# Attention with its factor b in the feature split and p by max alone; batch 0 and the adjacency are the first loads, then the weight tiles

## The chip, the cores and the metric

The kernel runs on the eight cores of one Trainium2 chip. Each core has a tensor engine (TensorE, PE in the profile), a vector engine (VectorE, DVE), a scalar engine (ScalarE, ACT), GpSimd (POOL) and a queue that issues its DMAs (SyncE, SP). Every core works on four of the 32 batches, on its own. The metric is the device time of the slowest core in microseconds (us).

## What is computed

Two layers over x of shape (32, 256, 512), each on a normalised and rectified input, each added to x. The first is an attention over the 512 columns whose scores come from one number per column (q and k); the second mixes the 256 rows by two kinds of similarity, masked by the adjacency.

```python
h = relu(layernorm(x))                        # over the 512 columns
q, k = einsum('c,bcn->bn', wq, h), einsum('c,bcn->bn', wk, h)
s = leaky_relu(q[:, None, :] + k[:, :, None], 0.01)
agg = einsum('bcn,bmn->bcm', h, softmax(s, axis=-1))
x = x + relu(einsum('oc,bcm->bom', adj, agg) + bm[None, :, None])
h = relu(layernorm(x))
z_l, z_g, v = h @ W_lang.T, h @ W_grav.T, h @ W_V.T
# K_l: cosines of z_l, K_g: exp(-distance of z_g); each times adj,
# without the diagonal, and divided by its row sum
K = w_l * K_l + (1 - w_l) * K_g
x = x + (K @ v) @ W_O.T
```

## The kernel before

Every matrix product is done with operands split in two float32r parts, hi and lo, as three matmuls (hi hi, hi lo, lo hi: `three`). A hi part is a rounding copy, by ScalarE as a rule, a lo part a subtraction, by VectorE or GpSimd. The rows that the product writes are in one of eight PSUM banks, which a table of numbers gives to each.

For each of the four batches n of a core the first layer goes: `stats`, `moments`, `norm_terms` (VectorE) and `norm_scale` (GpSimd) give the mean and the inverse deviation; `h_make` and `h_high` (ScalarE) and `h_low` (GpSimd) make h; `adj_h` (24 matmuls, 258 columns wide) multiplies it by the transposed adjacency with wq and wk as two more columns, `ae`. The result, one bank for each 128 columns j, is split by `ha_high` and `ha_low`; its last two columns are q and k (`qk_take`). `q_tops`, `q_row` and `q_maximum` give the greatest q, `arguments` gives q less that and k_pos = max(k + greatest q, 0). Because leaky_relu's exponential is a maximum of two, the unnormalised attention is p = max(v b, a) with a = exp(q_less), b = exp(0.01 q_less), one number per row, and v = exp(-0.99 k_pos), one per column. `columns` takes the exponentials, `v_turn` transposes v in one matmul, `v_spread` writes it to all rows by four shuffles, and `p_make` writes p_f, four tiles of 128x512 a batch. `p_high` (ScalarE) rounds p_f to p_hi, `p_low` subtracts (VectorE for three tiles, GpSimd for the fourth) into a ring of six. `attend` multiplies ha by p (12 matmuls, 512 wide, for each half o), `p_total` (GpSimd) adds the four tiles for the denominators, which `total`, `z_total`, `z_column` and `rz_to_row` turn into a row; `over_z`, `relu_bias` and `residual` finish x.

W_O and W_V are first multiplied with each other: `wov_half` (16 tiles of three matmuls) once W_V (named z_hi, z_lo in its staging) and W_O (v_hi, v_lo) have been loaded and split. The second layer follows: h2 is made, transposed (`h2_transpose`), multiplied into v (`v_block`) and z (`z_block`, LANG and GRAV, two batches at a time, 12 matmuls of 512 each), then come the similarity matrices (`gram`, `other_half`), their masks and sums, `k_transpose`, and the mixing `mix`.

The order of the work on each engine is written out by hand as a list of calls, with semaphores between engines. In each call of a product the last arguments name what frees its bank. TensorE starts with 41 filler transposes (`warm`), and nine more stand ahead of `rz_to_row(1)`. The loads are one queue on SyncE, in the order of its calls; x of batches 2 and 3 waits until W_O, staged in the same memory, is split.

Of the kernel before, what the change touches and what calls it, by code (L numbers as in the profile page):

```python
# [7 lines left out]
def adjacency_two_layer_kernel(nc: bass.Bass, x, adj, adj_ext, bm_t, w_v, w_o_t, w_lang_t, w_grav_t,  # L8
# [19 lines left out]
    RING = 6  # L28
    V, O, LANG, GRAV = 0, 1, 2, 3

    with ExitStack() as ctx:
# [83 lines left out]
        vt_bank = {0: bank[2], 1: bank[7], 2: bank[5], 3: bank[6]}
        num_bank = {(0, 0): bank[6], (0, 1): bank[2], (1, 0): bank[3], (1, 1): bank[0], (2, 0): bank[2],
                    (2, 1): bank[6], (3, 0): bank[4], (3, 1): bank[2]}
        tt_bank = {0: bank[6], 1: bank[7], 2: bank[3], 3: bank[2]}
        rz_bank = {0: bank[0], 1: bank[6], 2: bank[6], 3: bank[2]}
        ht_bank = {0: bank[6], 1: bank[2], 2: bank[7], 3: bank[3], 4: bank[7], 5: bank[6], 6: bank[0], 7: bank[7]}  # L120
        z_bank = {(LANG, 0, 0): bank[3], (GRAV, 0, 0): bank[3], (LANG, 0, 1): bank[6], (GRAV, 0, 1): bank[5],
                  (LANG, 0, 2): bank[6], (GRAV, 0, 2): bank[4], (LANG, 0, 3): bank[2], (GRAV, 0, 3): bank[1],
                  (LANG, 1, 0): bank[5], (GRAV, 1, 0): bank[7], (LANG, 1, 1): bank[2], (GRAV, 1, 1): bank[5],
                  (LANG, 1, 2): bank[1], (GRAV, 1, 2): bank[1], (LANG, 1, 3): bank[2], (GRAV, 1, 3): bank[6]}
# [1379 lines left out]
```

## Time and profile before

| | us |
|---|---|
| median of 3 runs | 185.54 (185.37 to 185.84) |
| span of the profiled execution, slowest core | 184.0 |
| spans of the eight cores | 181.7 to 184.0 |
| TensorE busy | 167.7 (91%) |
| VectorE busy | 135.6 (74%) |
| ScalarE busy | 82.2 (45%) |
| GpSimd busy | 59.9 (33%) |

The profiled execution is one of its own; its span, from the first to the last instruction of core 0, is what the trace measures. A busy time is the time in which at least one instruction of the engine runs. A matmul's own time overlaps that of the next, so the time from start to start is its price in a row of them.

### The profile page before, as it was taken

The numbers are of one execution on the slowest core, as the hardware profiler recorded it, in microseconds if no ns is written. First come the engines' busy times: TensorE is split into PE (matmuls) and PEld (weight loads), VectorE is DVE, ScalarE is ACT, GpSimd is POOL, SyncE is SP. The second block draws the span as 40 slices with busy tenths as digits, with TensorE's granted clock in tenths as the row PEclk, the third lists the DMA queues.
The fourth block names the chain that finished last, engine by engine and source line by source line (L and its number), as shares of the span: only waits on it lengthen the run. The fifth ranks groups of instructions, "written<-read, shape, count | busy, mean of one in ns | idle before, by whom it ended". The sixth has DMA issues, their size and how long they took to land.

```text
span 184.0 us, 2770 instructions; the slowest of 8 cores (181.7 to 184.0 us)
## 1 busy us (share of the span) xinstructions
PE 167.7 (91%) x888; PEld 142.3 (77%) x888; DVE 135.6 (74%) x362; ACT 82.2 (45%) x162; POOL 59.9 (33%) x61
## 2 busy tenths in 40 slices
PE   6963997996789499999999999999999999999993
PEld 6953786775669478887888888989888989988883
DVE  1819799999999999898992451664558768787643
ACT  2439485958706735655313115541134651325410
POOL 1219489995928975001930010110000002000000
PEclk9998799998799969999999999999999999999999
DMA  6598693000000000000000000000000001031014
GB/s 136 154 321 300 231 227 119 0 2 0 0 4 2 0 0 2 4 0 0 0 0 4 0 0 0 0 5 0 2 0 4 0 0 57 0 118 59 0 57 171
DMA packets 5614, 9.09 MB, mean 49 GB/s; under 512 B 864, under 2 KB 1632, under 8 KB 5600
## 3 DMA queue, kind: packets, MB, share of 16 engines
q1 hardware_dynamic: 5600, 8.92, 15.6%
q8 instruction: 7, 0.11, 0.2%
q14 instruction: 7, 0.06, 0.1%
HBM read 6.82 MB, written 2.10 MB: 48 GB/s over the span
## 4 chain that ended last, share of the span: by engine, by line
PE 68%; DVE 20%; DMA 5%; issue 4%; SPq 2%; DVEq 0%
PE bank L663 18%; PE bank L665 18%; PE bank L664 17%; DMA x_res<-x_dram 5%; PE bank L773 4%; PE bank L774 4%; DVE p_f L1070 4%; DVE p_lo L959 3%; DVE bn L991 2%; PE bank L786 2%; DVE x_res L1100 2%; PE bank L738 1%; DVE ha_lo L959 1%; DVE v_lo L959 1%; DVE v_row L1061 1%
## 5 line engine op out<-in xcount | busy, mean ns | idle before, releaser
L1111 DVE SCALAR_TENSOR_TENSOR z_lo<-z_hi,bank 128x512 fp32r<-128x512 f32 x16 | 10.6, 682 | 10.9 <-ACT z_hi L475 10.8
L991 DVE BATCH_NORM_STATS2 bn<-x_res 128x6 f32<-128x512 f32 x16 | 10.7, 685 | 7.8 <-DMA x_res<-x_dram 7.7
L475 ACT ACTIVATE z_hi<-bank 128x512 fp32r<-128x512 f32 x16 | 9.1, 598 | 16.0 <-PE bank L665 9.9
L277 POOL TENSOR_TENSOR rstd<-var,minus_half 128x2 f32<-128x2 f32 x7 | 5.1, 729 | 33.6 <-DVE var L1001 33.6
L1070 DVE TENSOR_SCALAR p_f<-v_row,col_b,col_a 128x512 f32<-128x512 f32 x16 | 15.8, 1026 | 0.1
L773 PE MATMUL bank<-z_hi 128*128 128x256 f32 x64 | 15.8, 286 | 0.0
L663 PE MATMUL bank<-wov_hi,ht_hi 128*128 128x512 f32 x32 | 13.5, 423 | 2.4 <-DVE ht_lo L959 2.4
L315 POOL TENSOR_TENSOR r_norm<-sq_lm,minus_half 128x2 f32<-128x2 f32 x4 | 2.7, 692 | 39.7 <-DVE sq_lm L1129 39.7
L774 PE MATMUL bank<-z_hi,z_lo 128*128 128x256 f32 x64 | 15.6, 282 | 0.0
L959 DVE TENSOR_TENSOR p_lo<-p_f,p_hi 128x512 fp32r<-128x512 f32 x12 | 14.2, 1202 | 0.2 <-issue 0.2
L663 PE MATMUL bank<-p_hi,ha_hi 128*128 128x512 f32 x32 | 13.2, 412 | 1.2 <-DVE p_lo L959 1.2
L665 PE MATMUL bank<-wov_hi,ht_lo 128*128 128x512 f32 x32 | 13.2, 412 | 0.0
L663 PE MATMUL bank<-ae_hi,h_hi 128*128 128x258 f32 x32 | 10.5, 327 | 2.9 <-DVE wov_lo L959 1.2
L664 PE MATMUL bank<-wov_lo,ht_hi 128*128 128x512 f32 x32 | 13.1, 409 | 0.0
L663 PE MATMUL bank<-ht_hi,lang_hi 128*128 128x512 f32 x32 | 13.0, 406 | 0.0
L663 PE MATMUL bank<-ht_hi,grav_hi 128*128 128x512 f32 x32 | 12.9, 403 | 0.0
L664 PE MATMUL bank<-ht_lo,grav_hi 128*128 128x512 f32 x32 | 12.6, 395 | 0.0
L665 PE MATMUL bank<-ht_hi,grav_lo 128*128 128x512 f32 x32 | 12.6, 395 | 0.0
L664 PE MATMUL bank<-ht_lo,lang_hi 128*128 128x512 f32 x32 | 12.6, 395 | 0.0
L665 PE MATMUL bank<-ht_hi,lang_lo 128*128 128x512 f32 x32 | 12.6, 395 | 0.0
L665 PE MATMUL bank<-p_hi,ha_lo 128*128 128x512 f32 x32 | 12.6, 393 | 0.0
L664 PE MATMUL bank<-p_lo,ha_hi 128*128 128x512 f32 x32 | 12.5, 391 | 0.0
(146 smaller groups left out, 480.1 us busy)
## 6 DMA issues: line engine op xcount, KB each, us to landing
x_res<-x_dram SPq DMA_DIRECT2D x8, 256.0 KB, 5.0
out_dram<-x_res SPq DMA_DIRECT2D x7, 256.0 KB, 2.1
x_res<-w_o_t_dram SPq DMA_DIRECT2D x2, 512.0 KB, 7.0
k_both<-w_v_dram SPq DMA_DIRECT2D x2, 512.0 KB, 8.8
h<-w_lang_t_dram SPq DMA_DIRECT2D x2, 512.0 KB, 8.0
k_both<-w_grav_t_dram SPq DMA_DIRECT2D x2, 512.0 KB, 6.1
y<-adj_ext_dram SPq DMA_DIRECT2D x1, 258.0 KB, 4.9
adjz<-adj_dram SPq DMA_DIRECT2D x1, 256.0 KB, 8.6
```

The lines of the kernel that those rows point to most:

```text
L277: pool.tensor_tensor(rstd[:, layer, n], var[:, layer, n], minus_half[:], ALU.pow).then_inc(s_rstd[layer], 1)
L475: act.activation(z_hi[:, e], z_bank[kind, i, e][:], ACT.Copy, scale=0.5).then_inc(s_zhi[kind], 1)
L663: pe.matmul(o, a_hi, b_hi, start=first, stop=False)
L664: pe.matmul(o, a_hi, b_lo, start=False, stop=False)
L665: return pe.matmul(o, a_lo, b_hi, start=False, stop=last)
L773: pe.matmul(o, z_hi[:, e, m], z_hi[:, e, own], start=e == 0, stop=False)
L774: mm = pe.matmul(o, z_lo[:, e, m], z_hi[:, e, own], start=False, stop=e == NB - 1)
L786: mm = pe.transpose(gt_bank[kind, n][:, t * C + u * 128:t * C + (u + 1) * 128], k_both[:, kind - LANG, n % 2, u, t * 128:(t + 1) * 128], i ...
L959: return dve.tensor_tensor(o, f, hi.bitcast(fp32), ALU.subtract)
L991: dve.bn_stats(bn[:, layer, n, t], x_res[:, n, t]).then_inc(s_bn[layer], 1)
L1070: dve.tensor_scalar(p_f[:, j], v_row[:], col_b[:, n, j:j + 1], col_a[:, n, j:j + 1], ALU.mult, ALU.max).then_inc(s_pf, 1)
L1111: dve.scalar_tensor_tensor(out=z_lo[:, e], in0=z_hi[:, e].bitcast(fp32), scalar=-2.0, in1=z_bank[kind, i, e][:], op0=ALU.mult, op1=ALU.add ...
```

## The change

It does three things, and writes the order of the whole program anew.

First, p is factored: p = b max(v, c) with c = exp(0.99 q_less). The factor b goes into the features (`ha_high` scales by it while it rounds, `ha_low` likewise), and p' = max(v, c) is made in its two parts straight from PSUM: `p_high` is now VectorE's, a maximum that rounds, `p_low` a maximum and a subtraction in one. There is no p_f. v comes as a row by `k_row`, four transposes of k_pos instead of one of v, after which `v_exp` takes the exponential of the bank twice, to v_row in SBUF (for GpSimd) and in place (for VectorE). GpSimd sums b max(v, c) itself: `p_first` and three `p_add`, seven instructions a batch in the place of four. The ring has eight tiles, two whole batches.

Second, the loads: after x of batch 0 and `ae` come V and O by tiles of 128 rows in turns (eight loads instead of four of twice the size), and the bias and the two scalars are last. `wov_half` becomes `wov_part`, one k tile at a time.

Third, `over_z` and `relu_bias` work in place in PSUM, `residual` reads PSUM, and `first_terms` loses its negated mean. The nine filler transposes are gone, the first 41 stay.

```diff
+                act.activation(ha_hi[:, n % 2, j], ha_bank[n, j][:, 0:C], ACT.Copy, scale=col_b[:, n, j:j + 1]
+                               ).then_inc(s_hahi, 1)
...
+            def v_exp(n):
+                act.wait_ge(s_kr, n + 1)
...
+                act.activation(v_row[:, n % 2], kr_bank[n][:], ACT.Exp, scale=SLOPE - 1.0).then_inc(s_vrow, 1)
+                act.activation(kr_bank[n][:], kr_bank[n][:], ACT.Exp, scale=SLOPE - 1.0).then_inc(s_vexp, 1)
...
+            def k_row(n, *free):
+                ready(*free)
+                pe.wait_ge(s_arg, n + 1)
+                pe.wait_ge(s_ident, 2)
+                for j in range(NB):
+                    mm = column_to_row(kr_bank[n][:, j * 128:(j + 1) * 128], k_pos[:, n, j:j + 1])
+                mm.then_inc(s_kr, 1)
...
-                dve.tensor_scalar(p_f[:, j], v_row[:], col_b[:, n, j:j + 1], col_a[:, n, j:j + 1],
-                                  ALU.mult, ALU.max).then_inc(s_pf, 1)
+            def p_high(n, j):
...
+                dve.tensor_scalar(p_hi[:, c % RING], kr_bank[n][:], col_c[:, n, j:j + 1], None, ALU.max
+                                  ).then_inc(s_phi, 1)
...
+                dve.scalar_tensor_tensor(out=p_lo[:, c % RING], in0=kr_bank[n][:], scalar=col_c[:, n, j:j + 1],
+                                         in1=p_hi[:, c % RING].bitcast(fp32), op0=ALU.max, op1=ALU.subtract
+                                         ).then_inc(s_plo, 1)
...
+            def p_add(n, j):
+                pool.tensor_scalar(p_term[:, j % 2], v_row[:, n % 2], col_c[:, n, j:j + 1], col_b[:, n, j:j + 1],
+                                   ALU.max, ALU.mult).then_inc(s_part, 1)
+                pool.wait_ge(s_part, (2 * NB - 1) * n + 2 * j)
+                pool.tensor_tensor(p_sum[:], p_sum[:], p_term[:, j % 2], ALU.add).then_inc(s_part, 1)
...
-                dve.tensor_tensor(y[:, o], num_bank[n, o][:], rz_row[:, n % 2], ALU.mult).then_inc(s_yn, 1)
+                dve.tensor_tensor(num_bank[n, o][:], num_bank[n, o][:], rz_row[:, n % 2], ALU.mult).then_inc(s_yn, 1)
...
+            def wov_part(d, k, *free):
+                ready(*free)
+                pe.wait_ge(s_wlo[V], k + 1)
+                pe.wait_ge(s_wlo[O], k + 1)
```

The order, at three places. SyncE's loads before, from the start to the last of V (x_res<-w_o_t_dram is O, k_both<-w_v_dram is V):

```order
L196 DMA x_res<-x_dram 128x512 x2
L199 DMA y<-adj_ext_dram 128x2x258
L202 DMA bm_col<-bm_t_dram 128x2
L215 DMA x_res<-w_o_t_dram 128x2x512
L208 DMA gate<-gate_logit_dram 128x1
L209 DMA sig<-log_sigma_dram 128x1
L215 DMA k_both<-w_v_dram 128x2x512
L196 DMA x_res<-x_dram 128x512
L215 DMA k_both<-w_v_dram 128x2x512
```

and the same stretch of its queue after:

```order
L194 DMA x_res<-x_dram 128x512 x2
L197 DMA ae_f<-adj_ext_dram 128x2x258
L213 DMA k_both<-w_v_dram 128x512
L213 DMA x_res<-w_o_t_dram 128x512
L213 DMA k_both<-w_v_dram 128x512
L213 DMA x_res<-w_o_t_dram 128x512
```

The three small loads have left the front, and V and O come in halves of the former pieces.

VectorE at p of batch 0, before (v_lo<-x_res,v_hi is a low part of W_O):

```order
L1061 STREAM_SHUFFLE v_row<-bank 128x128 x4
L1070 TENSOR_SCALAR p_f<-v_row,col_b,col_a 128x512 x3
L991 BN_STATS bn<-x_res 128x6
L1070 TENSOR_SCALAR p_f<-v_row,col_b,col_a 128x512
L959 TENSOR_TENSOR wov_lo<-bank,wov_hi 128x512
L959 TENSOR_TENSOR p_lo<-p_f,p_hi 128x512
```

and after, with what stands ahead of it:

```order
L1046 SCALAR_TENSOR_TENSOR ha_lo<-bank,col_b,ha_hi 128x256
L970 TENSOR_TENSOR v_lo<-x_res,v_hi 128x512
L1072 TENSOR_SCALAR p_hi<-bank,col_c 128x512 x4
L1078 SCALAR_TENSOR_TENSOR p_lo<-bank,col_c,p_hi 128x512
L1002 BN_STATS bn<-x_res 128x6 x2
L970 TENSOR_TENSOR wov_lo<-bank,wov_hi 128x512 x2
```

The last low part of W_O now stands right ahead of the four p_hi; shuffles and p_f are gone.

GpSimd after the split of V, before (rstd and nmr are norm_scale, adjz the adjacency's mask):

```order
L325 TENSOR_TENSOR z_lo<-k_both,z_hi 128x512
L294 TENSOR_TENSOR h_lo<-h,h_hi 128x512 x2
L306 TENSOR_TENSOR p_sum<-p_f 128x512
L310 TENSOR_TENSOR p_sum<-p_sum,p_f 128x512 x2
L288 TENSOR_TENSOR p_lo<-p_f,p_hi 128x512
```

and after:

```order
L319 TENSOR_TENSOR z_lo<-k_both,z_hi 128x512 x4
L279 TENSOR_TENSOR rstd<-var,minus_half 128x2
L282 TENSOR_TENSOR nmr<-nmean,rstd 128x2
L296 TENSOR_SCALAR p_sum<-v_row,col_c,col_b 128x512
L301 TENSOR_SCALAR p_term<-v_row,col_c,col_b 128x512
L304 TENSOR_TENSOR p_sum<-p_sum,p_term 128x512
L288 TENSOR_TENSOR h_lo<-h,h_hi 128x512 x2
L301 TENSOR_SCALAR p_term<-v_row,col_c,col_b 128x512
L304 TENSOR_TENSOR p_sum<-p_sum,p_term 128x512
```

The sum of batch 0 is split around the low parts of h of batch 1, with seven instructions in the place of three and a p_lo.

## Rows read from the trace of the kernel before

**Rows 1.** cores: span and mean granted clock.

```profile
core 0: 184.0 us, clock 0.972
```

**Rows 2.** stretches: length, busy PE, PEld, DVE, ACT, POOL, granted clock, DMA share, GB/s.

```profile
8.78:24.00 15.22, 10.71 (x52) 8.83 (x51) 10.02 (x32) 8.96 (x22) 8.04 (x8) 0.89 0.84 275
24.00:68.40 44.40, 37.05 (x193) 30.62 (x193) 44.13 (x97) 27.85 (x57) 36.55 (x30) 0.92 0.12 31
68.40:181.20 112.80, 112.77 (x606) 95.78 (x605) 76.90 (x222) 42.29 (x80) 13.24 (x15) 1.00 0.04 15
```

**Rows 3.** TensorE in order of time: start us, us, what.

```profile
9.94 0.28 PE L664 MATMUL bank<-ae_lo,h_hi 128*128 128x258 f32 x1
10.06 0.28 PE L665 MATMUL bank<-ae_hi,h_lo 128*128 128x258 f32 x1
...
18.01 0.63 PE L664 MATMUL bank<-v_lo,z_hi 128*128 128x512 f32 x1
18.43 0.63 PE L665 MATMUL bank<-v_hi,z_lo 128*128 128x512 f32 x1
...
21.18 0.39 PE L663 MATMUL bank<-v_hi,z_hi 128*128 128x512 f32 x1
21.41 0.40 PE L664 MATMUL bank<-v_lo,z_hi 128*128 128x512 f32 x1
...
35.32 0.47 PE L663 MATMUL bank<-p_hi,ha_hi 128*128 128x512 f32 x1
```

**Rows 4.** what TensorE waited for: us in total, times, longest.

```profile
PE bank L663 <- DVE v_lo L959: 4.5, 1, 4.5
...
PE bank L702 <- ACT col_b L421: 0.2, 1, 0.2
```

**Rows 5.** in order of time, ScalarE and GpSimd at the first weights.

```profile
12.30 1.15 ACT L372 ACTIVATE z_hi<-k_both 128x512 fp32r<-128x512 f32 x2 [3.84 <-DMA k_both<-w_v_dram]
...
13.01 1.27 POOL L325 TENSOR_TENSOR z_lo<-k_both,z_hi 128x512 fp32r<-128x512 f32 x1 [6.08 <-ACT z_hi L372]
```

**Rows 6.** stretches of 1 us while the loads come in, columns as in rows 2.

```profile
8.00:9.00 1.00, 1.00 (x11) 0.92 (x10) 1.00 (x2) 0.46 (x1) 0.00 (x0) 1.00 0.12 17
...
10.00:11.00 1.00, 1.00 (x10) 1.00 (x10) 0.00 (x0) 0.00 (x0) 0.00 (x0) 1.00 1.02 375
```

**Rows 7.** VectorE by line from 24.0 to 68.4 us: busy us, mean ns, idle before.

```profile
L1070 DVE TENSOR_SCALAR p_f<-v_row,col_b,col_a 128x512 f32<-128x512 f32 x12 | 12.8, 1105 | 0.0
...
L1100 DVE TENSOR_TENSOR x_res<-x_res,y 128x512 f32<-128x512 f32 x4 | 5.9, 1496 | 0.0
...
L959 DVE TENSOR_TENSOR wov_lo<-bank,wov_hi 128x512 fp32r<-128x512 f32 x4 | 2.6, 680 | 0.0
```

**Rows 8.** VectorE in order of time: start us, us, what.

```profile
37.27 1.10 DVE L1000 TENSOR_SCALAR nmean<-mv 128x2 f32<-128x2 f32 x1
...
85.75 0.55 DVE L1070 TENSOR_SCALAR p_f<-v_row,col_b,col_a 128x512 f32<-128x512 f32 x1
...
94.84 0.68 DVE L1111 SCALAR_TENSOR_TENSOR z_lo<-z_hi,bank 128x512 fp32r<-128x512 f32 x1
...
138.70 0.69 DVE L1168 TENSOR_TENSOR k_both<-bank,k_both 128x512 f32<-128x512 f32 x1 [1.56 <-PE bank L786]
...
144.17 1.69 DVE L1206 SCALAR_TENSOR_TENSOR k_both<-k_both,coef 128x256 f32<-128x256 f32 x4 [0.32 <-ACT k_both L513]
```

**Rows 9.** GpSimd by line, the whole span.

```profile
L288 POOL TENSOR_TENSOR p_lo<-p_f,p_hi 128x512 fp32r<-128x512 f32 x4 | 6.5, 1627 | 1.8 <-ACT p_hi L372 1.8
...
L325 POOL TENSOR_TENSOR lang_lo<-h,lang_hi 128x512 fp32r<-128x512 f32 x4 | 5.1, 1290 | 0.0
...
L320 POOL TENSOR_SCALAR_AFFINE_SELECT adjz<-adjz 128x512 f32<-128x512 f32 x1 | 0.6, 627 | 0.0
```

**Rows 10.** the chain that ended last, two of its pieces.

```profile
138.23 0.87 PE bank L786 x8
...
148.53 0.87 PE bank L802 x8
```

More of the change, by code:

```diff
@@ L115, in adjacency_two_layer_kernel @@
[L115 to L124, printed above, removed]
@@ new lines, in _ @@
+            wov_part(1, 3)
+            wov_part(2, 0, s_halo, 2)
+            wov_part(2, 1)
+            wov_part(2, 2)
+            wov_part(3, 0, s_halo, 1)
+            wov_part(2, 3)
+            adj_h(1, 0)
+            adj_h(1, 1, s_ovlo, 2)
+            adj_h(1, 2, s_halo, 3)
+            adj_h(1, 3, s_ovlo, 1)
+            wov_part(3, 1)
+            q_row(1, s_ovlo, 3)
+            wov_part(3, 2)
+            wov_part(3, 3)
+            k_row(1, s_halo, 4)
+            total(0, s_qmax, 2)
@@ new lines, in _ @@
+            attend(0, 0, s_plo, 4)
+            adj_h(2, 0, s_zsum, 1)
+            adj_h(2, 1, s_halo, 5)
+            adj_h(2, 2, s_halo, 7)
+            rz_to_row(0, s_halo, 6)
+            adj_h(2, 3, s_ovlo, 4)
+            attend(0, 1, s_halo, 8)
+            q_row(2, s_rz, 1)
+            total(1, s_plo, 8)
+            attend(1, 0, s_qmax, 3)
+            k_row(2, s_halo, 10)
+            adj_h(3, 0, s_halo, 9)
+            adj_h(3, 1, s_halo, 11)
+            adj_h(3, 2, s_x1[1], 1)
+            adj_h(3, 3, s_x1[0], 1)
@@ new lines, in _ @@
+            rz_to_row(1, s_zsum, 2)
+            q_row(3, s_halo, 12)
+            attend(1, 1, s_rz, 2)
+            attend(2, 0, s_qmax, 4)
+            h2_transpose(0, 0, s_halo, 13)
+            attend(2, 1, s_plo, 12)
+            h2_transpose(0, 1, s_x1[1], 2)
+            k_row(3, s_x1[0], 2)
+            v_block(0, 0, s_htlo, 1)
+            total(2, s_htlo, 2)
+            h2_transpose(1, 0, s_halo, 16)
+            h2_transpose(1, 1, s_halo, 15)
+            v_block(0, 1, s_halo, 14)
@@ new lines, in _ @@
+            z_block(GRAV, 0, 2, s_zlo[GRAV], 1)
+            z_block(GRAV, 0, 3, s_zlo[GRAV], 2)
+            other_half(LANG, 0, s_zlo[GRAV], 3)
+            v_block(0, 2, s_glc, 2)
+            v_block(0, 3, s_x1[1], 4)
+            other_half(LANG, 1, s_vlo, 2)
+            h2_transpose(2, 0, s_vlo, 1)
+            h2_transpose(2, 1, s_zlo[GRAV], 4)
+            gram(GRAV, 0, s_x1[0], 4)
+            h2_transpose(3, 0, s_htlo, 6)
+            h2_transpose(3, 1, s_htlo, 5)
+            gram(GRAV, 1, s_rz, 4)
@@ new lines, in _ @@
+            k_transpose(0, s_vlo, 4)
+            gram(LANG, 3, s_dist, 1)
+            k_transpose(1, s_ktlo, 1)
+            z_block(GRAV, 1, 3, s_ls, 1)
+            mix(0, 0, s_glc, 4)
+            other_half(LANG, 2, s_zlo[GRAV], 7)
+            other_half(LANG, 3, s_zlo[GRAV], 8)
+            gram(GRAV, 2, s_zlo[GRAV], 6)
+            gram(GRAV, 3, s_ls, 3)
+            norm_row(2, s_ggc, 3)
+            v_block(1, 0, s_glc, 3)
+            other_half(GRAV, 2, s_kn, 6)
+            norm_row(3, s_out, 1)
@@ L1284, in _ @@
             ha_low(1, 0)
             ha_low(1, 1)
[L1286 to L1291 removed]
+            ha_low(1, 2)
             p_low(1, 0)
[L1293 to L1296 removed]
             qk_take(2, 0)
```

811 lines of the change are left out of this document (368 added, 443 removed).

## The prediction

> **What bounds the kernel now.** I read the cores first: core 0 is the slowest with 184.0 us of span [rows 1]; the median of the runs, 185.54, lies 1.5 above that span, so the profiled execution stands for them. Then the busy times by stretch [rows 2]. From 68.4 us to 181.2 us TensorE is busy 112.77 of 112.80 us at a granted clock of 1.00: that stretch is as long as its matmuls, and only fewer matmuls would shorten it. Before it TensorE is neither full nor always at full clock (0.89 and 0.92), while VectorE is busy 44.13 of 44.40 us from 24.0 to 68.4, and GpSimd 36.55. So the front is bound by the loads until the first weight product and by VectorE after it, and the rest by TensorE.
>
> How much is to be had: the front's matmuls cost, start to start at full clock, 0.12 us (258 wide) and 0.23 us (512 wide) [rows 3]; a transpose I take at 0.109, an eighth of the 0.87 us of eight [rows 10]. Between 8.8 and 68.4 us there are 96 of 258 wide (11.4 us), 48 weight products (11.1), 48 of attention (11.1), 11 of the first value block (2.6) and 30 transposes (3.3): 39.5 us of work in 59.6, so 20.1 us are lost. The eight waits of TensorE after its start add to 11.7 us, led by the 4.5 us until the first weight product [rows 4]; matmuls at half clock (1.2 GHz instead of 2.4), 0.42 us start to start at 18 us [rows 3], cost about 4.2 (busy time times the missing share of the clock [rows 2]); nine filler transposes 1.0; the rest is short gaps at each restart. **The change cannot gain more than these 20.1 us**.
>
> **Part 1, the loads.** The first weight rounding starts at 12.30 us, waiting for its load, and GpSimd's low part at 13.01 [rows 5]. The queue moves only 17 GB/s between 8 and 9 us, 375 between 10 and 11 [rows 6]: this hole stands where the one-element scalars and the bias column are in the queue, ahead of the 512 KB tiles. After, they are last, and the tiles of V and O are 256 KB each and alternate. 2.8 MB (x of batch 0, the extended adjacency, all of V and O) at about 350 GB/s land by about 13 us instead of 14.5 or later, and the first pair by 8 to 8.5. ScalarE rounds O and V 0 by 9.7 us, GpSimd's first low part takes 1.3 to 1.5 more: 11.1. The adjacency products end at 11.9 as before (same data, same 24 matmuls), so the weight products start at 12.5 instead of 16.65, and with TensorE not idle the half-clock time behind that wait goes too. The last low part of O is VectorE's, behind two ha_low: 16.7 us; six parts and k_row fill TensorE until then (12.5 + 6 x 0.7 + 0.45 = 17.1). Nothing waits. The weight products and adj_h of batch 1 end at 25.3 us.
>
> **Part 2, p.** Removed on VectorE: 16 p_f and 12 p_lo, in the front at 1.10 us each, both from SBUF, plus four shuffles a batch (0.2 us apart, 0.85 a batch). Added: 16 p_hi and 16 p_lo, both read from PSUM. wov_lo is the nearest row (PSUM and SBUF in): 0.68 in the same stretch in which GpSimd is busy 36.55 of 44.40 us [rows 2, 7]. z_lo is the nearest scalar_tensor_tensor, 0.68 too, but without GpSimd beside it [rows 8]. Such rows start 0.60 apart back to back, since the end of one overlaps the next. The ends are 0.60 and, if GpSimd holds these too, the 1.10 of p_f; I take 0.60. The uncontended p_f would be cheaper, and speaks against the change: where GpSimd stands idle one takes 0.55 us [rows 8]. The Trainium skill (VectorE: DVE Perf Modes, "Why PSUM operands drop a tier") says that a float32 operand in PSUM is processed at one element a cycle, where one from SBUF could go at two; by that alone p_hi would be a loss of 0.1 us each, but the row of 1.10 us says that the fast form isn't had beside GpSimd. Per batch: before 4 x 1.10 + 3 x 1.10 + 0.85 = 8.6; after 8 x 0.60 = 4.8. The residual falls from 1.50 to about 0.65, since it now reads PSUM [rows 7]: 1.7 a batch. So VectorE loses about 5.5 us a batch, 16 us over the three in the front, and no longer decides.
>
> ScalarE loses 16 p_hi copies and gets 8 exponentials of 512 (from PSUM, 0.60 each as wov_hi); it has room. TensorE gets four transposes a batch for one: 12 more, **+1.3 us**, all on the path, since TensorE is full. Scaling by b rides along in ha_high and ha_low at no cost in instructions.
>
> **Part 3, GpSimd.** Per batch it did three additions and one p_lo; now it does four tensor_scalar and three additions. A two-input operation is 1.29 us in lang_lo and 1.63 in p_lo, the least and the most stretched of its groups [rows 9]. No trace row shows a tensor_scalar of 512 there. Ends: 0.63 us (affine_select, one input, same width) and 1.63 [rows 9]. I take 0.8, near the one-input row. The Trainium skill (GPSIMD Engine Reference, "4.1 Engine selection") calls one-input work roughly line-rate and two-input work about twice as slow as VectorE's; by the cycle count of its section 3.1 an estimate of 0.44 us plus dispatch would follow, which would leave the sum as it is. Up to total(2), the transposes that wait for batch 2's sum, GpSimd has 24 two-input and 12 one-input operations: 24 x 1.29 + 12 x 0.8 + 4.2 for small ones + 9.7 start + 1.5 waits = 56 us. TensorE reaches total(2) at 59.5.
>
> **The walk.** Taking each engine in order with these lengths: attend(0,0) starts at 28.8 us (35.3 before [rows 3]; held by total(0), p_low(0,3) at 28.5), attend(0,1) 35.0, total(1) 38.3 (GpSimd 38.3, VectorE 38.1, TensorE 37.8: a tie), attend(1,0) 38.8, adj_h of batch 3 from 42.2 (GpSimd's h_low), attend(1,1) 46.8 (a wait of 1 us for q of batch 3), attend(2,1) 53.0, first v_block 56.7, total(2) 59.5, first z_block 63.8. By 63.8 TensorE has done 50.9 us of work in 55.0: 4.1 lost instead of 20.1. From there it has work in hand and I leave the rest as long as it is.
>
> A walk has no jitter. I add: three times VectorE's small operation held by GpSimd (nmean at 37.27: 1.10 us, 0.9 more than its like [rows 8]), 2.6; one half-clock spell, 1.4; restart gaps 1.5. Lost: 4.1 + 5.5 = 9.6. **Span = 184.0 - (20.1 - 9.6) + 1.3 = 174.8; with the 1.5 us between span and median: 176.3.**
>
> **Rivals.** (a) *The walk as it is*: 184.0 - 16.0 + 1.3 + 1.5 = 170.8. For it: PSUM rows do not stretch beside GpSimd. Against: ties at total(0), total(1) and total(2), any of which can slip. 0.12.
> (b) *GpSimd becomes the bound.* With tensor_scalar as dear as an addition, 36 x 1.35 + 15.4 = 64.0 against 59.5: +4.5, 180.8. For: its share in the front is already 0.82. 0.18.
> (c) *The weights come no earlier*, the hole not being the scalars': the first product at 15.5, +3.0 and the half clock behind it 1.6: 180.9. 0.08.
> (d) *The dense stretch opens.* k_transpose(0) has 8.6 us of cover behind other_half(GRAV) after, 9.4 before (from 139.1 to 148.53), and VectorE's chain there (7.2 us in the trace, from 138.7 to 145.9 [rows 8, 10]) gets two v_low more, 8.4. A slip costs 1 to 3 us: 178. 0.07.
> (e) *Slower.* One mechanism: GpSimd stretched by VectorE as before, all 36 operations up to total(2) at 1.75: 63 + 15.4 = 78.4, 18.9 behind TensorE: 189.7. It ends slower from a mean of 1.63 us on ((59.5 + 14.7 - 15.4) / 36). Its p_lo had just that [rows 9], but beside VectorE work in SBUF that goes away. 0.06.
> (f) *VectorE and TensorE gain nothing*, as p_hi and p_lo from PSUM take 1.1 too: then VectorE holds the front as before, 185. 0.04.
>
> **The numbers.** Forecast 0.45 for 173.5 to 179, most likely 176.3. The range from 171 to 182.5 leaves out half of (a), a little of (b) and (c), (e) and (f). A measurement of this kernel tells apart about 0.3%. Faster by more than that 0.90, within it 0.03, slower 0.07.
>
> **What would show it.** First weight product near 12.5 us and no half clock before 25; p_hi and p_lo near 0.65 us with GpSimd busy; tensor_scalar on GpSimd near 0.8; attend(0,0) near 29 and the start of the unbroken busy stretch some 10 us earlier in work done; VectorE with idle time in the front; the later stretch at 1.00. Wrong would make it: GpSimd as the releaser of total(1) or total(2), waits after 70 us, or a half clock that lasts.

## The result, and the profile after

| | before | after |
|---|---|---|
| median, us | 185.84 (185.37 to 187.01, 5 runs) | 193.31 (193.19 to 204.15, 5 runs) |
| ratio to before | | 1.042 (95% interval 1.038 to 1.047) |
| span of the profiled execution, slowest core | 184.0 | 191.6 (188.4 to 191.6) |
| VectorE, GpSimd busy | 135.6, 59.9 | 121.8, 83.2 |

One execution in the chip's slower state, 204.15 us, widens the range; the ratio leaves it out. The change costs 4.2%, where the forecast was 176.3 us, a gain. The same stretches as [rows 2], of core 5, the slowest after (length, busy PE, PEld, DVE, ACT, POOL, granted clock, DMA share, GB/s):

```profile
8.78:24.00 15.22, 11.32 (x61) 9.18 (x62) 13.81 (x28) 11.27 (x23) 10.12 (x8) 1.00 0.81 235
24.00:68.40 44.40, 34.85 (x178) 28.79 (x177) 32.83 (x87) 22.68 (x49) 41.39 (x33) 0.88 0.14 41
68.40:181.20 112.80, 108.97 (x577) 91.90 (x576) 67.11 (x201) 40.74 (x77) 29.65 (x26) 0.97 0.02 6
```

From 24 to 68.4 us VectorE has fallen from 44.13 to 32.83 us, as intended, and GpSimd has risen from 36.55 to 41.39 of 44.40. TensorE does less work than before and at a lower clock, and the last stretch is no longer full. GpSimd by line, columns as in [rows 9]:

```profile
L301 POOL TENSOR_SCALAR p_term<-v_row,col_c,col_b 128x512 f32<-128x512 f32 x12 | 24.9, 2072 | 0.0
L304 POOL TENSOR_TENSOR p_sum<-p_sum,p_term 128x512 f32<-128x512 f32 x12 | 15.4, 1282 | 1.0
L296 POOL TENSOR_SCALAR p_sum<-v_row,col_c,col_b 128x512 f32<-128x512 f32 x4 | 8.3, 2074 | 1.7 <-ACT v_row L431 1.7
L319 POOL TENSOR_TENSOR lang_lo<-h,lang_hi 128x512 fp32r<-128x512 f32 x4 | 5.1, 1291 | 0.0
```

A tensor_scalar with two operations takes 2.07 us, against the 0.8 that I took and the 1.63 that I gave as its upper end. The chain of work that ended last shows what it does (start us, us, what):

```profile
35.31 1.26 POOL p_sum L304
...
37.79 2.07 POOL p_sum L296
39.87 1.26 POOL h_lo L288
41.12 2.07 POOL p_term L301
...
45.50 2.06 POOL p_term L301
47.64 1.27 POOL p_sum L304
48.90 2.05 POOL p_term L301
51.04 1.27 POOL p_sum L304
52.45 1.09 PE bank L726 x4
```

The chain enters GpSimd at 19.9 us and leaves it at 52.3, and it runs through GpSimd again from 62.6 to 78.1, over the sum of batch 2. GpSimd starts the sum of batch 1 when that of batch 0 is done, and total(1), the four transposes of L726, starts at 52.45. Then what TensorE waited for (us in total, times, longest), and TensorE at that place (start us, us, what, idle before):

```profile
PE bank L726 <- POOL p_sum L304: 8.6, 3, 4.6
PE bank L655 <- POOL h_lo L288: 2.3, 2, 1.7
...
PE bank L740 <- ACT h L456: 1.9, 1, 1.9
```

```profile
52.45 1.09 PE L726 MATMUL bank<-ident,p_sum 128*128 128x128 f32 x4 [4.59 <-POOL p_sum L304]
...
53.76 0.63 PE L656 MATMUL bank<-p_lo,ha_hi 128*128 128x512 f32 x1
54.19 0.63 PE L657 MATMUL bank<-p_hi,ha_lo 128*128 128x512 f32 x1
...
77.32 0.63 PE L726 MATMUL bank<-ident,p_sum 128*128 128x128 f32 x4 [1.96 <-POOL p_sum L304]
```

The wait costs twice. Behind it the matmuls come 0.43 us apart instead of 0.23, the pitch of the half clock (1.2 GHz) of [rows 3]. On core 5 this happened behind all three waits for a sum (2.1, 4.6 and 2.0 us; same columns as the stretches above):

```profile
36.50:41.00 4.50, 4.28 (x14) 3.49 (x15) 3.59 (x9) 4.50 (x11) 4.50 (x4) 0.62 0.01 2
...
52.40:58.00 5.60, 5.55 (x16) 4.58 (x17) 3.66 (x7) 0.00 (x0) 5.60 (x5) 0.53 0.02 4
...
80.00:85.00 5.00, 5.00 (x17) 4.23 (x17) 2.49 (x4) 2.66 (x5) 3.32 (x3) 0.50 0.00 0
```

Busy time times the missing share of the clock gives 1.6, 2.6 and 2.5 us, 6.7 together. On core 0, whose first wait for a sum was 0.7 us, the clock from 34 to 42 us stayed at 1.00, and only the other two waits had a slow spell behind them. The third spell has a hidden releaser: TensorE waited for h of L456, which is h2_make(1) on ScalarE; that waited for norm_scale(1,1), which stands behind the seven instructions of batch 2's sum on GpSimd (its rstd at 77.17).

VectorE from 24.0 to 68.4 us, columns as in [rows 7]:

```profile
L1078 DVE SCALAR_TENSOR_TENSOR p_lo<-bank,col_c,p_hi 128x512 fp32r<-128x512 f32 x12 | 8.6, 739 | 0.0
L1072 DVE TENSOR_SCALAR p_hi<-bank,col_c 128x512 fp32r<-128x512 f32 x8 | 5.8, 739 | 0.0
...
L1101 DVE TENSOR_TENSOR x_res<-bank,x_res 128x512 f32<-128x512 f32 x2 | 1.4, 680 | 0.0
```

With GpSimd busy 93% of the stretch, p_hi and p_lo, which read PSUM, take 0.74 us, 0.66 from start to start, and the residual 0.68 instead of 1.50. These prices came close to the forecast.

The loads differ from core to core. Core 4, then core 5, at their first product with the adjacency and their first weight product:

```profile
8.68 0.36 PE L655 MATMUL bank<-ae_hi,h_hi 128*128 128x258 f32 x1 [0.61 <-DVE h_lo L1031]
...
12.58 0.47 PE L655 MATMUL bank<-v_hi,z_hi 128*128 128x512 f32 x1
```

```profile
10.78 0.36 PE L655 MATMUL bank<-ae_hi,h_hi 128*128 128x258 f32 x1 [2.12 <-DVE h_lo L1031]
...
14.43 0.47 PE L655 MATMUL bank<-v_hi,z_hi 128*128 128x512 f32 x1
```

On six of eight cores the weight products start between 12.58 and 13.23 us (forecast 12.5); on cores 2 and 5 at 15.75 and 14.43. Their adjacency products started 2 us later (10.58 and 10.78 us), and those of core 2 then ran mostly at half clock (mean 0.72 from 10 to 16 us), so they ended at 15.2.

### The profile page after: what moved, and what is told of

Read it like the earlier page. It is cut to its first block, busy times and chain, and to the rows that moved or that the text cites. A ratio compares the mean times of both kernels' runs of the same rounds, so it can differ in the third digit from the quotient of the medians.

```text
span 191.6 us, 2725 instructions; the slowest of 8 cores (188.4 to 191.6 us)
## 1 busy us (share of the span) xinstructions
PE 170.0 (89%) x891; PEld 142.9 (75%) x891; DVE 121.8 (64%) x331; ACT 77.2 (40%) x150; POOL 83.2 (43%) x74
## 4 chain that ended last, share of the span: by engine, by line
PE 62%; POOL 24%; DVE 5%; DMA 4%; issue 2%; ACT 1%; SPq 0%; POOLq 0%
PE bank L655 16%; PE bank L656 16%; PE bank L657 16%; POOL p_term L301 10%; POOL p_sum L304 5%; PE bank L775 4%; PE bank L776 4%; DMA ae_f<-adj_ext_dram 4%; POOL p_sum L296 3%; POOL h_lo L288 2%; PE bank L740 2%; PE bank L788 2%; POOL rstd L279 2%; PE bank L660 1%; DVE bn L1002 1%
## 5 line engine op out<-in xcount | busy, mean ns | idle before, releaser
L301 POOL TENSOR_SCALAR p_term<-v_row,col_c,col_b 128x512 f32<-128x512 f32 x12 | 24.9, 2072 | 0.0
L1112 DVE SCALAR_TENSOR_TENSOR z_lo<-z_hi,bank 128x512 fp32r<-128x512 f32 x16 | 10.8, 685 | 13.2 <-ACT z_hi L479 13.2
L304 POOL TENSOR_TENSOR p_sum<-p_sum,p_term 128x512 f32<-128x512 f32 x12 | 15.4, 1282 | 1.0
L655 PE MATMUL bank<-p_hi,ha_hi 128*128 128x512 f32 x32 | 14.7, 460 | 0.0
L656 PE MATMUL bank<-p_lo,ha_hi 128*128 128x512 f32 x32 | 13.9, 435 | 0.0
L655 PE MATMUL bank<-wov_hi,ht_hi 128*128 128x512 f32 x32 | 13.9, 435 | 0.0
L657 PE MATMUL bank<-p_hi,ha_lo 128*128 128x512 f32 x32 | 13.7, 429 | 0.0
L655 PE MATMUL bank<-ae_hi,h_hi 128*128 128x258 f32 x32 | 9.5, 298 | 4.4 <-POOL h_lo L288 2.3
L970 DVE TENSOR_TENSOR ht_lo<-bank,ht_hi 128x512 fp32r<-128x512 f32 x8 | 5.3, 685 | 11.7 <-ACT ht_hi L375 11.7
L655 PE MATMUL bank<-ht_hi,lang_hi 128*128 128x512 f32 x32 | 12.7, 398 | 0.0
L656 PE MATMUL bank<-ht_lo,lang_hi 128*128 128x512 f32 x32 | 12.7, 396 | 0.0
L657 PE MATMUL bank<-ht_hi,lang_lo 128*128 128x512 f32 x32 | 12.7, 396 | 0.0
```

The source lines that it names most:

```text
L301: pool.tensor_scalar(p_term[:, j % 2], v_row[:, n % 2], col_c[:, n, j:j + 1], col_b[:, n, j:j + 1], ALU.max, ALU.mult).then_inc(s_part, 1)
L304: pool.tensor_tensor(p_sum[:], p_sum[:], p_term[:, j % 2], ALU.add).then_inc(s_part, 1)
L655: pe.matmul(o, a_hi, b_hi, start=first, stop=False)
L656: pe.matmul(o, a_hi, b_lo, start=False, stop=False)
L657: return pe.matmul(o, a_lo, b_hi, start=False, stop=last)
L1112: dve.scalar_tensor_tensor(out=z_lo[:, e], in0=z_hi[:, e].bitcast(fp32), scalar=-2.0, in1=z_bank[kind, i, e][:], op0=ALU.mult, op1=ALU.add ...
```

## Experiments

The theories: (1) GpSimd's tensor_scalar, 2.07 us, is the loss; (2) it is the loads, through the late adjacency of the worst core; (3) it is the new order or VectorE's work from PSUM. Ratios are to the kernel before, which ran beside each on the same chip.

**1. GpSimd without its tensor_scalars.**

```diff
...
-                pool.tensor_scalar(p_term[:, j % 2], v_row[:, n % 2], col_c[:, n, j:j + 1], col_b[:, n, j:j + 1],
-                                   ALU.max, ALU.mult).then_inc(s_part, 1)
...
-                pool.tensor_tensor(p_sum[:], p_sum[:], p_term[:, j % 2], ALU.add).then_inc(s_part, 1)
...
+                pool.tensor_tensor(p_sum[:], p_sum[:], v_row[:, n % 2], ALU.add).then_inc(s_part, 2)
```

> The changed kernel without GpSimd's sixteen tensor_scalars: p_sum is made of four additions of v_row alone, so the terms max(v, c) b are left out of the denominators. Everything else, the order too, is as in the changed kernel. Up to total(2) GpSimd loses nine operations of 2.07 us and gets three of 1.28 for three of 2.07: 21 us less. Theory 1 (the loss is GpSimd's tensor_scalar, 2.07 us instead of the 0.8 I took): GpSimd is then ready for total(2) near 56 us as in the prediction's walk, the long waits of TensorE for p_sum and the half clock behind them go, and the time is the forecast's 176.3 plus the 2 us by which the adjacency lands later: 176 to 180. Theory 2 (the late loads) leaves 191 to 193. Theory 3 (the new order or VectorE's maxima from PSUM cost it): 187 or more, with TensorE waiting for VectorE instead.

Measured: 180.31 us, ratio 0.969 (0.964 to 0.974): 13 us less than the change, and no wait for p_sum is left. Theories 2 and 3 fall as the main cause. In the profiled execution six cores have spans of 174.5 to 176.4 us, near the 174.8 of the forecast; cores 1 and 4, where the adjacency was late again (first product 10.8 and 10.5 us), 179.1 and 180.3. The time is 0.3 us above the expected 176 to 180, and the two late cores set it in that execution. On core 5, one of the six, VectorE is now full (stretch from 24 to 60 us), and total(2) starts at 64.83 us:

```profile
24.00:60.00 36.00, 31.00 (x174) 25.25 (x174) 35.97 (x89) 22.94 (x48) 25.89 (x26) 1.00 0.06 21
```

```profile
64.83 0.60 PE L723 MATMUL bank<-ident,p_sum 128*128 128x128 f32 x4
```

Core 0 had its adjacency early in both kernels, so it compares best: its span fell from 189.0 to 174.6 us, and its total(2) moved from 74.58 to 64.90.

**2. What the forms cost on GpSimd.** Of the four tensor_scalars of a batch three change form.

```diff
+                if j == 1:
+                    pool.tensor_scalar(p_term[:, j % 2], v_row[:, n % 2], col_c[:, n, j:j + 1], None, ALU.max
...
+                elif j == 2:
+                    pool.tensor_scalar(p_term[:, j % 2], v_row[:, n % 2], col_b[:, n, j:j + 1], col_c[:, n, j:j + 1],
+                                       ALU.mult, ALU.add).then_inc(s_part, 1)
+                else:
+                    pool.tensor_scalar(p_term[:, j % 2], v_row[:, n % 2], 0.5, 1.5, ALU.max, ALU.mult
...
```

> A measurement of a cost: in the changed kernel three of GpSimd's four tensor_scalars of a batch get another form, which leaves wrong terms in the denominators: j = 1 a maximum alone with one operand from a column, j = 2 multiply and add with two operands from columns, j = 3 maximum and multiply by two constants. The first of a batch stays as it is (2.07 us). If the price is that of two passes, one for each operation, j = 1 takes about half, 1.0 to 1.1 us, and j = 2 and 3 stay at 2.07. If it is the operands from columns, j = 3 is the cheap one (0.6 to 1.3) and j = 1 lies between. If it is the maximum, j = 2 is the cheap one. If it is one price for any tensor_scalar of 512 on GpSimd, all stay at 2.07.

GpSimd by line (L302 is j = 1, L305 j = 2, L308 j = 3):

```profile
L308 POOL TENSOR_SCALAR p_term<-v_row 128x512 f32<-128x512 f32 x4 | 7.7, 1928 | 0.0
...
L302 POOL TENSOR_SCALAR p_term<-v_row,col_c 128x512 f32<-128x512 f32 x4 | 6.3, 1563 | 0.0
...
L305 POOL TENSOR_SCALAR p_term<-v_row,col_b,col_c 128x512 f32<-128x512 f32 x4 | 3.1, 769 | 0.0
```

One operation costs 1.56, constants instead of columns save 0.14, and multiply-and-add costs 0.77. I read this as "the maximum is dear". A second measurement took the forms that tell that apart: j = 1 multiply and maximum, j = 2 a multiplication alone, j = 3 subtract and multiply.

```diff
-                    pool.tensor_scalar(p_term[:, j % 2], v_row[:, n % 2], 0.5, 1.5, ALU.max, ALU.mult
...
+                    pool.tensor_scalar(p_term[:, j % 2], v_row[:, n % 2], col_c[:, n, j:j + 1], col_b[:, n, j:j + 1],
+                                       ALU.subtract, ALU.mult).then_inc(s_part, 1)
```

> A second measurement of GpSimd's forms, in the changed kernel again, with wrong terms in the denominators: j = 1 multiply and maximum with two operands from columns (the maximum second), j = 2 a multiplication alone, j = 3 subtract and multiply with two operands from columns. The first of a batch stays (2.07 us). If the maximum is what costs, wherever it stands: j = 1 about 2.07, j = 2 at most 0.77 and j = 3 about 0.77. If only a maximum in the first place costs: j = 1 near 0.8 to 1.3. If multiply and add was cheap as a pair of its own: j = 3 near 2.

```profile
L302 POOL TENSOR_SCALAR p_term<-v_row,col_b,col_c 128x512 f32<-128x512 f32 x4 | 8.3, 2086 | 0.0
L308 POOL TENSOR_SCALAR p_term<-v_row,col_c,col_b 128x512 f32<-128x512 f32 x4 | 8.3, 2084 | 0.0
...
L305 POOL TENSOR_SCALAR p_term<-v_row,col_b 128x512 f32<-128x512 f32 x4 | 6.3, 1570 | 0.0
```

The reading falls. A multiplication alone costs 1.57, and a pair without a maximum 2.08. Of the six forms tried five cost 1.56 to 2.09 us, whatever the arithmetic; only multiply-and-add is cheap, and why stays open. The two kernels took 189.42 and 190.38 us, between the change and experiment 1, with the sum of a batch 2.0 and 0.5 us shorter than after; one run each is too little to weigh these times.

**3. The small loads in front again.** The bias and the scalars go back between the adjacency and the weights.

```diff
             load_ae()
+            load_bm()
+            load_weight(O, 0)
+            load_scalars()
             load_weight(V, 0)
-            load_weight(O, 0)
```

> The changed kernel with its bias column and the two scalars loaded where the kernel before had them, directly behind the adjacency, with the first tile of O between them, then the first of V. Theory 2 (the weight tiles behind the adjacency slow its landing, 8.6 us instead of 6.6): the adjacency lands near 6.6 again, the first adjacency product starts near 8.8 instead of 10.8, and all of the front moves by up to 2 us: 191.3 to 192.5, since GpSimd works without a gap from 20.8 us on and what feeds it there comes 1 to 2 us earlier. Theory 1 alone: no more than 0.5 us of gain, 192.8 to 193.5, as the later first weight product takes back what the adjacency gains.

Measured: 193.09 us, ratio 1.040 (1.035 to 1.044), the change's own. The adjacency products start at 8.5 to 9.4 us on all eight cores, so the adjacency came as early as theory 2 asks, and it bought nothing. The waits for p_sum are as after:

```profile
PE bank L726 <- POOL p_sum L304: 8.6, 3, 4.6
```

While GpSimd holds the front, the late adjacency is not what costs.

**4. The terms on VectorE.** The same tensor_scalar, from PSUM, on VectorE; GpSimd only adds.

```diff
+            def p_terms(n):
+                dve.wait_ge(s_part, (NB - 1) * n)
+                for j in range(NB):
+                    dve.tensor_scalar(p_term[:, j], kr_bank[n][:], col_c[:, n, j:j + 1], col_b[:, n, j:j + 1],
+                                      ALU.max, ALU.mult).then_inc(s_term, 1)
```

> The changed kernel with the four terms b max(v, c) of a batch made by VectorE, from PSUM, in the same form of instruction that GpSimd had; GpSimd only adds them, three additions a batch, behind h_low of the next batch. v_row and its exponential go. It computes the same as the reference. VectorE gets 16 operations of about 0.68 us, 8.2 us in the front, and has 11.6 us of idle there. GpSimd loses 16 of 2.07. Theory 1: 178 to 182, with VectorE near full in the front. Theory 3 (VectorE's work from PSUM or the order is what costs): no gain or a loss, 191 to 197.

Measured: 194.53 us, ratio 1.044 (1.039 to 1.050). This missed theory 1's range by 12.5 us and lies inside theory 3's, so by its time alone the run speaks for theory 3. The trace (core 6; columns as in [rows 2], then VectorE by line) shows a new bound in the place of the old, VectorE busy 42.39 of 44.40 us and GpSimd 26.93:

```profile
24.00:68.40 44.40, 31.39 (x170) 25.81 (x169) 42.39 (x95) 20.93 (x45) 26.93 (x27) 0.92 0.15 48
```

```profile
L1064 DVE TENSOR_SCALAR p_term<-bank,col_c,col_b 128x512 f32<-128x512 f32 x12 | 8.9, 804 | 0.0
...
L1048 DVE TENSOR_SCALAR k_pos<-qk,q_max 128x4 f32<-128x4 f32 x3 | 3.9, 1305 | 0.0
```

TensorE now waits for VectorE's p_lo (3.4 us) and wov_lo (2.7), and only 2.4 us, once, for p_sum. I had costed the terms against VectorE's 11.6 us of idle time in the change, but 6.5 of these were waits for the transposes of GpSimd's sums, 3.2 for TensorE's products and 1.7 for a load; without GpSimd's tensor_scalars VectorE has no idle time (experiment 1: 35.97 of 36.00). The second line is new: k_pos, four numbers a row, took 1.31 us (before, its q_less and k_pos took 0.22 to 0.23 in this stretch).

**5. The terms on ScalarE.** b max(v, c) = relu(b v - a) + a. On GpSimd, h_low of the next batch goes ahead of the sums, as in experiment 4.

```diff
+                for j in range(NB):
+                    act.activation(term(j), v_row[:], ACT.Relu, scale=col_b[:, n, j:j + 1],
+                                   bias=col_na[:, n, j:j + 1]).then_inc(s_term, 1)
...
+                pool.tensor_scalar(p_sum[:], p_term[:, 0], one_col[:, 0:1], a_sum[:, n:n + 1], ALU.mult, ALU.add
...
+            h_low(1, 0)
+            h_low(1, 1)
             p_first(0)
             p_add(0, 1)
-            h_low(1, 0)
-            h_low(1, 1)
             p_add(0, 2)
...
```

> The changed kernel with GpSimd's maxima made by ScalarE: since b max(v, c) = relu(b v - a) + a with a = b c = exp(q_less), ScalarE makes four relus of 128x512 a batch from v_row (about 0.6 us each, 2.4 us a batch, two small exponentials and copies besides), VectorE adds up the four numbers a of a row (0.15 us), and GpSimd has one multiply-and-add (0.77 us by the measurement of forms) and three additions (1.28): 4.6 us a batch instead of 12.1. It computes the same as the reference. Theory 1 (the price of the maximum on GpSimd is the loss): as the kernel that left the terms out, 180 (178 to 183), since ScalarE had 22 us of idle in the front. Rival, that the terms' work has to be paid wherever it is done (as on VectorE, 194.5): ScalarE's relus delay ha_high and h_make, 186 or more.

Measured: 184.06 us, ratio 0.989 (0.986 to 0.993). It computes all that the reference does, is 9 us faster than the change and 1.1% faster than before, with the change's p from PSUM and its order on all engines but for GpSimd's h_low: with experiment 1, which kept the order whole, theory 3 falls, and the loss was GpSimd's. How much of these 9 us is the place of h_low and not the price of the terms was not measured: no run moved it alone. The time is 1.1 us above the expected 178 to 183. A relu took 0.81 us instead of 0.6:

```profile
L439 ACT ACTIVATE p_term<-v_row,col_na,col_b 128x512 f32<-128x512 f32 x12 | 8.9, 809 | 0.1
```

The relus delay rz_row (VectorE waited 2.65 us for it, with p_hi and p_lo of batch 1 behind); experiment 7 asks what that is worth. With experiment 3's diff on top:

> The kernel of the previous run with the small loads back between adjacency and weights. In the changed kernel two of eight cores had their first adjacency product at 10.6 to 10.8 us instead of 8.7 to 9.6; with the small loads in front all eight lay between 8.5 and 9.4, but the time was the same, as GpSimd held every core. Theory 2b (the landing of the adjacency on the worst core costs what it did on cores 1 and 4 without the terms: spans 179 and 180 against 175 on the others): once GpSimd no longer holds, this order is 2 to 4 us faster than the previous run: 176 to 179. Rival: the first weight product comes 1 us later on each core (13.5 to 14.3 instead of 12.6 to 13.3) and VectorE, full from 24 to 60 us, holds all cores alike: no gain, within 0.7 us of the previous run.

184.55 us, ratio 0.993 (0.988 to 0.997), not told apart from the one without. The adjacency products now start between 8.5 and 9.5 us on all cores, where three cores of the previous run had 10.4 to 11.2, and the slowest spans are 182.5 and 182.8 us. So where the small loads stand doesn't matter here either, and theory 2 in its second form isn't borne out. That a late adjacency costs some 4 us where nothing else holds is read only from cores 1 and 4 of experiment 1.

**6. Part 1 alone, in the kernel before.**

```diff
             load_ae()
-            load_bm()
+            load_weight(V, 0)
             load_weight(O, 0)
-            load_scalars()
-            load_weight(V, 0)
+            load_weight(V, 1)
+            load_weight(O, 1)
             load_x(1, 0)
...
```

> The kernel before with part 1 of the change alone, as far as its order on the engines allows: V and O by tiles of 128 rows in turns directly behind the adjacency, x of batch 1 between them as before, the bias and the scalars last (ScalarE's two exponentials of them move behind the sums they need). The prediction's step for it: the first weight product some 3 to 4 us earlier (12.5 to 13.5 instead of 16.65). If VectorE alone sets the front from 24 us on (busy 44.13 of 44.40 us), most of that is given back: 184 to 186. If the early weights carry through: 181 to 183. If the worst core's adjacency is late by 2 us here too: 186 to 188.

Measured: 183.64 us, ratio 0.988 (0.982 to 0.993). The first weight product starts at 13.6 to 15.0 us instead of 15.9 to 17.3, attend(0,0) at 32.3 to 35.1 instead of 34.4 to 36.0. The loads are a gain of their own, 1.2%, between the two ranges. By the medians of the eight cores the first weight product came 1.9 us earlier (16.55 to 14.63) and attend(0,0) 2.3 (35.20 to 32.92), and the time fell by 2.3: the early start was not given back in front of VectorE, but it was only about half of the 4 us that the prediction had.

**7. What is left.** First k_pos goes to ScalarE in the kernel of experiment 5, whose VectorE showed

```profile
18.22 0.22 DVE L1081 TENSOR_SCALAR k_pos<-qk,q_max 128x4 f32<-128x4 f32 x1
...
33.93 1.14 DVE L1080 TENSOR_SCALAR q_less<-qk,q_max 128x4 f32<-128x4 f32 x1
34.98 1.30 DVE L1081 TENSOR_SCALAR k_pos<-qk,q_max 128x4 f32<-128x4 f32 x1
```

```diff
+                act.activation(k_pos[:, n], qk[:, n, :, 1], ACT.Relu, bias=q_max[:, n:n + 1]).then_inc(s_kpos, 1)
```

> The kernel with ScalarE's terms, and k_pos made by ScalarE too (a relu of four numbers a row with the greatest q as its bias) instead of by VectorE. In that kernel VectorE's two tensor_scalars of 128x4 at 33.9 us took 1.14 and 1.30 us where they take 0.22 at 18.1, before GpSimd works on 128x512 tiles, and TensorE's k_row(1) waits for the second. If the small operations are held by GpSimd, k_row(1) and with it the exponential, the sum and p_hi of batch 1 come some 2 us earlier, and again 1.3 at batch 2: 181 to 183. If the later wait for rz_row (2.65 us on VectorE at 46.8) decides anyway: 183.5 to 184.5, no gain.

182.96 us, ratio 0.982 (0.975 to 0.989): as expected in size, though its interval overlaps that of experiment 5, so the gain isn't shown by the times. Then two moves more, the rz_row copy with h_make(3) ahead of the weight roundings, and x of batch 2 first among the later loads, with the adjacency's mask behind W_lang:

```diff
             terms(1)
+            rz_rows(0)
+            h_make(3)
...
-            load_adj()
+            load_x(2, 0)
+            load_x(2, 1)
             load_weight(LANG, 0)
             load_weight(LANG, 1)
-            load_x(2, 0)
-            load_x(2, 1)
+            load_adj()
```

> The previous kernel with two moves more. ScalarE does rz_rows(0), h_make(3) and h_high(3) ahead of the roundings of W_lang and W_grav instead of behind six of them (VectorE waited 2.65 us for rz_row at 46.8, and with it p_hi and p_lo of batch 1 and total(1)); x of batch 2 is loaded ahead of the adjacency and W_lang (VectorE waited 1.17 and 0.81 us for it with the low parts of the weight product behind, for which TensorE waited 2.1). If these waits are what is left of the loss, 178 to 181: near the 176.3 forecast for the change. If another wait stands right behind each: 181.5 to 184.

188.62 us, ratio 1.013 (1.008 to 1.017): 4.6 us above the upper of its two ranges, and slower than the kernel before. What SyncE waited for, and VectorE at the place that followed:

```profile
SPq L203 <- DVE v_lo L995: 11.8, 1, 11.8
```

```profile
35.48 0.70 DVE L1027 BATCH_NORM_STATS2 bn<-x_res 128x6 f32<-128x512 f32 x1 [5.91 <-DMA x_res<-x_dram]
```

x of batch 2 waits for the low parts of W_O, and the queue stood for 11.8 us with W_lang, the adjacency, W_grav and x of batch 3 behind it. The last was issued after 25 us, VectorE waited 5.9 us for it, and the copies of q and k of batch 1 stood behind that. I had counted the two transfers that move and not the wait that moves with them. The early h_make(3) is not the cause: ScalarE waited 0.26 us ahead of it. Without the load move, and with the copy of rz_row alone:

```diff
             terms(1)
+            rz_rows(0)
...
-            rz_rows(0)
             weight_high(LANG, 3)
```

> The kernel with ScalarE's terms and k_pos (182.96), its loads as in the changed kernel, and one copy moved: rz_rows(0) directly behind the terms of batch 1 on ScalarE, ahead of the six roundings of W_lang and W_grav. VectorE waited for it with p_hi and p_lo of batch 1 behind, and TensorE with total(1) behind those. If this wait is on the path: 1 to 2 us less, 181 to 182. The move of loads in the kernel before (x of batch 2 first) is left out: there SyncE's queue stood for 11.8 us at the wait for W_O's low parts with eight loads behind it, and x of batch 3 came at 35. If instead the move of the copy was what cost there: 185 or more.

182.03 us, ratio 0.980 (0.978 to 0.983), at the upper edge of the expected 181 to 182. It is 2.0% faster than before and faster than experiment 5 beyond both intervals; from the kernel with k_pos on ScalarE alone it is not told apart. From 24.0 to 68.4 us TensorE, VectorE and ScalarE are busy nearly alike:

```profile
24.00:68.40 44.40, 37.66 (x206) 31.43 (x204) 37.84 (x99) 35.31 (x76) 30.84 (x31) 0.96 0.16 41
```

Last, wov_low ahead of the statistics of batch 2:

```diff
+            wov_low(0)
+            wov_low(1)
             stats(0, 2, 0)
             stats(0, 2, 1)
-            wov_low(0)
-            wov_low(1)
```

> The same with VectorE's wov_low(0) and wov_low(1) ahead of the statistics of batch 2, which wait 1 to 2 us for their load: TensorE waited 1.7 to 2.1 us for wov_lo with adj_h of batch 1 behind. If that wait is on the path: 1 to 1.5 us less than the run before it, 180 to 181. If q and k of batch 1 are not what VectorE and ScalarE wait for, as the statistics of batch 2 end a little later: no difference.

182.99 us, ratio 0.983 (0.980 to 0.986): no gain, the second of its two answers.

## Why the prediction was wrong

**The step that failed is the price of a tensor_scalar in Part 3**, "I take 0.8, near the one-input row", the term 12 x 0.8 of its sum. The nearest rows were affine_select (0.63, one input) and p_lo (1.63, two inputs), and neither is a bound for a tensor_scalar with two operations and two operands from columns, which took 2.07. Put into the prediction's own formula it gives 24 x 1.28 + 12 x 2.07 + 15.4 = 71.0 us until GpSimd is ready for total(2), 11.5 behind TensorE's 59.5, hence 176.3 + 11.5 = 187.8. With 6.7 us of half clock where 1.4 was in the sum that makes 193.1, but the closeness to 193.31 is luck, as the parts are not the measured ones. On core 5 the sum of batch 2 was ready at 77.2, not 71.0: GpSimd's first large operation started at 11.6 instead of 9.7, and its waits behind that were 4.5 us instead of 1.5.

The trace closes the account in another way. On core 5 total(2) started at 77.32 instead of 59.5, 17.8 late, and behind it came 1.9 us of waiting for h and 2.5 of half clock. The bare walk has a span of 170.8 - 1.5 = 169.3, and 169.3 + 17.8 + 4.4 = 191.5, against 191.6 measured. Experiment 1 says how much of the 17.8 hangs on the tensor_scalars: between it and the change lie 12.5 on core 5, of which some 2 are the adjacency, late there only in the change, and 9.7 on core 0. The total(2) of experiment 1, at 64.8 on core 5, is 5.3 behind the walk's, as much as the 5.5 that the prediction added for jitter.

The Trainium skill (GPSIMD Engine Reference, "4.1 Engine selection") calls one-input work roughly line-rate, and I let it stand beside the low end. The measured 2.07, 1.93 and 1.57 us against 1.28 for a two-input addition of the same size speak against it; only multiply-and-add, 0.77, comes near.

Point by point:
- **Part 1.** First weight product forecast at 12.5: within 0.1 to 0.7 us on six cores, 2 to 3 us late on two. "The adjacency products end at 11.9 as before" held on the six (11.8 to 12.7); on cores 5 and 2 they ended at 13.9 and 15.2. The v_lo wait of 4.5 us is gone (0.3 left). "Nothing waits" missed by a wait of 1.1 us for k_pos at 17.9. No half clock before 25 us held on seven cores, not on core 2. Alone this part is worth 1.2% (experiment 6): in the order of before, the first weight product came 1.9 us earlier instead of 4.
- **Part 2.** p_hi and p_lo 0.66 apart (taken 0.60), residual 0.68 (taken 0.65), both with GpSimd at work: right within 0.06 us. VectorE's busy time fell by 11.3 us from 24 to 68.4 and by 13.8 over the whole span; the 16 us over three batches can't be read from that stretch, as less work falls into it (8 of the 12 p_hi). The rule of the Trainium skill (VectorE: DVE Perf Modes, "Why PSUM operands drop a tier") was no loss here, as the prediction argued from the row of 1.10.
- **The walk.** attend(0,0) was to start at 28.8 and started at 34.5 to 37.5. Experiment 1 splits this: without GpSimd's cost it starts at 32.2 on core 5. The 3.4 us that remain are the walk's own: there p_low(0,3) stands behind the arguments of batch 1 on VectorE and ends at 32.2, not 28.5. total(1) was a tie of three engines at 38.3; it started at 52.45, and of these 14 us 8 x 1.27 = 10.2 are the tensor_scalars up to there. "VectorE with idle time in the front" came, but not as room: of 11.6 us 6.5 were waits for the totals, and in experiment 1 it had none.
- **Rivals.** (b) and (e) name the mechanism, GpSimd as the bound, and had 0.24 together. (e) put the point from which it decides at a mean of 1.63 us over 36 operations. The measured mean is (24 x 1.28 + 12 x 2.07) / 36 = 1.54, under that point, and the kernel was slower all the same: I had reckoned (e) from the bare walk (170.8) and (b) from the forecast (176.3), and the clock was in neither point. From 176.3 the point is (59.5 + 9.2 - 15.4) / 36 = 1.48, with 9.2 the distance to 185.5. (c) did not come: the first weight product was early on six cores. Nor did (d): from 85 to 188 us TensorE is busy 103.00 of 103.00 us. Nor (f): p_hi and p_lo took 0.74 us, not 1.1.
- **The signs to look for.** "GpSimd as the releaser of total(1) or total(2), waits after 70 us" were named as what would make it wrong, and both are there, at 52.45 and at 77.32 and 79.82 us.

## What to carry to other kernels

Price an operation by its exact form on its engine: where no row of the trace shows that form, the nearest rows are no bounds, and where an engine gets twelve of them in front of a gate, ask what they do at a price above the dearest row before you call them hidden (here 2.07 us against 1.63). When work is taken off the engine that bounds, ask which engine receives it and redo its sum; idle time that is itself a wait for another engine isn't room (experiment 4). And a transfer or instruction takes its wait along when it is moved: everything behind it in the queue waits too (experiment 7).

## What the runs showed of the hardware

- GpSimd, 128x512 float32, tensor_scalar: 2.07 to 2.09 us with two operations and two operands from columns, 1.93 with two constants, 1.56 to 1.57 with one operation, but 0.77 for multiply-and-add. An addition of two tensors takes 1.28 in the sums of the changed kernel, never above 1.30, where those of the kernel before took 1.42.
- VectorE's small tensor_scalars from and to SBUF (128x4 or 128x2) take 0.15 to 0.23 us with GpSimd idle. Beside its operations of 1.28 us with two inputs they take up to 1.34, and end as GpSimd's ends: in experiment 5 k_pos ended at 36.28 us, h_low at 36.26. Beside its tensor_scalar of 2.07 us they took 0.16 to 0.68 and ended well before it (k_pos of the changed kernel at 33.94, the tensor_scalar at 35.24). Those with an operand in PSUM kept their time. The Trainium skill (SBUF — State Buffer, "SBUF: two separate sides") describes ports that VectorE and GpSimd share, locked for a whole instruction. The trace agrees beside the two-input operations, 1.30 against 0.22; beside the tensor_scalar, 0.68 of 2.07, it does not. With k_pos on ScalarE the time was 182.96 us instead of 184.06, which the intervals don't tell apart.
- The same queue of loads lands up to 2 us apart on different cores: the adjacency products of the changed kernel start between 8.66 and 10.78 us, and which cores are late changes from run to run.
